# Hybrid attention kernel: attention A's rotation order, transfer issue, value products, and the placing of ternary weights and first weight casts

**Profiler page.** One profiled execution on the slowest core, in us unless ns is written; L12 is line 12 of the kernel. 1 busy time (PEld: TensorE's weight loads), 2 busy tenths in 40 slices (PEclk: granted clock), 3 DMA queues, 4 the chain that ended last, 5 costly groups with the idle time before them and its releaser, 6 DMA issues.

```text
span 286.0 us, 4946 instructions; the slowest of 8 cores (282.3 to 286.0 us)
## 1 busy us (share of the span) xinstructions
PE 259.3 (91%) x1709; PEld 216.9 (76%) x1709; DVE 205.1 (72%) x498; ACT 153.4 (54%) x318; POOL 141.7 (50%) x142
## 2 busy tenths in 40 slices
PE   7699999999977995998999997999979999898895
PEld 5478677456555784797999896898969989797684
DVE  6747889489367599735869969489596894946553
ACT  6463236367722344046857576365773758665242
POOL 8560199100002058645867496585876849161300
PEclk9979999599999999598899997799988999999998
DMA  6968997000016004300002203012030000000001
GB/s 148 287 216 120 124 122 87 1 5 2 3 45 248 2 0 165 129 2 0 3 0 86 81 0 128 1 59 108 3 128 0 2 1 2 0 0 2 0 3 37
DMA packets 7732, 16.83 MB, mean 59 GB/s; under 512 B 1276, under 2 KB 3804, under 8 KB 7708
## 3 DMA queue, kind: packets, MB, share of 16 engines
q1 hardware_dynamic: 6960, 15.42, 20.4%
q10 hardware_dynamic: 748, 1.10, 3.1%
HBM read 13.06 MB, written 0.26 MB: 47 GB/s over the span
## 4 chain that ended last, share of the span: by engine, by line
PE 50%; DVE 19%; issue 9%; DMA 6%; POOL 6%; ACT 5%; SPq 2%; ACTq 1%; DVEq 0%; POOLq 0%
PE psum L1150 9%; PE psum L1529 9%; PE psum L1379 5%; DMA ffn_raw<-in_w 4%; PE psum L1555 4%; PE psum L1161 4%; PE psum L1289 3%; PE psum L1238 3%; DVE kst L980 2%; PE psum L1264 2%; DMA qs<-mT 2%; PE psum L1391 2%; PE psum L1515 2%; DVE big_lo L929 2%; PE psum L1516 2%
## 5 line engine op out<-in xcount | busy, mean ns | idle before, releaser
L669 ACT ACTIVATE relu<-psum,bias,scale 128x256 f32<-128x256 f32 x64 | 31.8, 568 | 6.5 <-PE psum L1516 6.3
L430 POOL TENSOR_TENSOR w_lo<-w_raw,w_hi 128x512 fp32r<-128x512 f32 (+1 forms) x24 | 29.3, 1232 | 11.8 <-DVE w_hi L910 11.8
L1529 PE MATMUL psum<-attn,vsb 128*128 128x256 f32 x128 | 32.5, 399 | 0.0
L838 DVE CUSTOM_DVE_ANT_0 xn<-psum,maskrow 128x512 f32<-128x512 f32 (+1 forms) x64 | 27.3, 487 | 6.5 <-PE psum L1238 5.8
L973 DVE TENSOR_TENSOR attn<-relu 128x512 f32<-128x512 f32 x32 | 28.2, 886 | 4.4 <-ACT relu L669 4.4
L600 ACT ACTIVATE U<-psum 128x512 f32<-128x512 f32 (+1 forms) x48 | 22.3, 528 | 14.2 <-PE psum L1276 13.6
L1529 PEld LDWEIGHTS psum<-attn,vsb 128*128 128x128 f32 x128 | 24.7, 203 | 3.0
L465 POOL TENSOR_TENSOR kvinv<-kvss,expo 128x8 f32<-128x8 f32 x8 | 13.1, 1636 | 25.3 <-DVE kvss L1019 25.3
L371 POOL TENSOR_TENSOR varied<-mv,eps 128x2 f32<-128x2 f32 (+1 forms) x8 | 1.6, 203 | 44.6 <-DVE mv L771 44.6
L1264 PE MATMUL psum<-qs,ks 64*128 64x512 f32 (+1 forms) x64 | 21.8, 394 | 1.1 <-DMA qs<-mT 1.1
L1161 PE MATMUL psum<-woa_hi 128*128 128x512 f32 x79 | 22.6, 430 | 0.0
(11 more groups left out here) (215 smaller groups left out, 786.5 us busy)
## 6 DMA issues: line engine op xcount, KB each, us to landing
w_raw<-in_wb SPq DMA_DIRECT2D x8, 896.0 KB, 4.8
ffn_raw<-in_w SPq DMA_DIRECT2D x3, 768.0 KB, 12.0
qs<-U SPq DMA_DIRECT2D x12, 128.0 KB, 9.6
ks<-U ACTq DMA_DIRECT2D x8, 128.0 KB, 10.2
qw_raw<-in_wq SPq DMA_DIRECT2D x4, 256.0 KB, 5.0
U<-in_wqk SPq DMA_DIRECT2D x2, 384.0 KB, 6.5
xres<-in_x SPq DMA_DIRECT2D x2, 256.0 KB, 3.5
ks<-U SPq DMA_DIRECT2D x4, 128.0 KB, 12.3
```

The lines of the kernel that those rows point to most:

```text
L430: pool.tensor_tensor(w_lo[p % 2][:, at], w_raw[p % 2][:, at], w_hi[p % 2][:, at].bitcast(F32), ALU.subtract).then_inc(w_lo_set, 1)
L669: act.activation(relu[hh][:, j, :], bank[SIM_BANKS[j // 2]][:, (j % 2) * OWN:(j % 2 + 1) * OWN], ACT.Relu, bias=bias[p % 2][:, j, hh:hh + ...
L838: last = dve.tensor_tensor_reduce(masked[:, (3 * n + j) % 2, c:c + w], bank[to][:, c:c + w], maskrow[:, S - w:S], 1.0, -3.0e38, ALU.add, A ...
L1529: last = pe.matmul(bank[AGG_BANKS[hh]][:, 0:OWN], vsb[p % 2][:, j, hh, :], attn[hh][:, j, :], start=(j == 0), stop=(j == TB - 1))
```

**Timings so far.**

| | us |
|---|---|
| Time before, median of 3 runs (lowest, highest) | 288.27 (287.02, 288.41) |
| The profiled execution, its own time | 288.1 |
| Its span, slowest core (all cores) | 286.0 (282.3 to 286.0) |
| Mean granted TensorE clock, by core | 0.944 to 0.962 |
| TensorE matmuls busy, share of the span | 259.3, 91% |
| VectorE busy | 205.1, 72% |
| ScalarE busy | 153.4, 54% |
| GpSimd busy | 141.7, 50% |
| Chain that ended last: TensorE, VectorE, issue, DMA, GpSimd, ScalarE | 50%, 19%, 9%, 6%, 6%, 5% |

**Task.**

```python
x = x + attn_a(layernorm(x))      # 4 x 512 x 256, 16 heads of 16, causal softmax
x = x + ffn(layernorm(x))         # weights quantised to -1, 0, 1
x = x + attn_b(layernorm(x))      # 16 heads, keys of 64, values of 128
x = x + ffn(layernorm(x))         # the same ternary weights

# attention A (biases: none; _rope rotates the "geo" half of queries and keys)
q = concat([split(x @ Wq_sem.T), rope(split(x @ Wq_geo.T))])
k = concat([split(x @ Wk_sem.T), rope(split(x @ Wk_geo.T))])
scores = where(causal, q @ k.T / sqrt(16), -big)
out = (softmax(scores) @ split(x @ Wv.T)) @ Wo.T

# ffn
gamma = mean(abs(w)); quantize(w) = clip(round(w / (gamma + 1e-8)), -1, 1)
ffn(x) = (sigmoid(x @ quantize(w1).T) * (x @ quantize(w2).T)) @ quantize(w3).T

# attention B: normalised queries, keys and values, per head
attn = relu(1 - r * (1 - q @ k.T)) ** 2
out = tanh_norm(attn @ v) * tanh(silu(gates)) * exp(ls_hws) ; out @ Wo
```

**Modification.**

- `parts` (the split rotated projections) gets memory of its own instead of a slice of `U`.
- The rotation multiplies the plain part of group g+1 before it makes the low part of group g. ScalarE sums one weight matrix before each of the first three groups' high parts, instead of two before the first group.
- SyncE issues all six stack rows of a group, and the transfers of the row maxima `mT`; ScalarE issues none.
- The copy of the maxima stands between the second and third exponential of a step. `values` goes in three pieces over three steps, and for the last group in three pieces that each wait for one of the last head's exponentials; the loop has two steps less.
- All three `ternary` operations and the copy behind them stand ahead of `attended_low(0)`.
- The high parts of attention B's weights for the first two head pairs are cast on ScalarE behind attention A, no longer on VectorE inside the first feed-forward.
- `keep_warm(8, ...)` ahead of the scores becomes `keep_warm(4, ...)`.

```diff
         rot = U[:, 3584:5632].rearrange("p (u y t) -> p u y t", u=2, y=2)
-        parts = U[:, 5632:9728].rearrange("p (g a t) -> p g a t", g=NG, a=2)
         vg = sa("vg", [P, TB, H, 2 * DH])
...
         ks = sa("ks", [P, NG // 2, GH, S], F32R)
+        parts = sa("parts", [P, NG, 2, S])
         region.close()
...
                 stack_row(sp, g, 0, 0, 0)
+                stack_row(sp, g, 1, 0, 0)
                 stack_row(sp, g, 0, 2, 0)
+                stack_row(sp, g, 1, 1, 0)
                 sp.wait_ge(pj_lo, g + 1)
...
             sp.dma_start(headsum[:, :], consts[:, 3 * P + 2 * S:3 * P + 2 * S + 2]).then_inc(ls_in, 16)
+            for q in range(DIRECT, PIECES):
+                k, g = divmod(PIECE * q, GH)
+                sp.wait_ge(m_copied, q + 1)
+                sp.wait_ge(p1_red, 3 * PIECE * (q + 1))
+                at = RG * (k % 2) + KROWS
+                sp.dma_start(qs[at:at + MROWS, k // 2, g:g + PIECE, :].rearrange("p h t -> p (h t)").bitcast(F32),
+                             mT[:, :]).then_inc(m_in[q], 16)
...
             act.activation(woa_hi[:, :, :].rearrange("p k c -> p (k c)"), woa_raw, ACT.Copy).then_inc(wa_hi, 1)
-            for w in range(2):
-                sum_weights(w)
             for g in range(NG):
+                if g < 3:
+                    sum_weights(g)
                 act.wait_ge(pj_rot, g + 1)
                 act.activation(parts[:, g, 0].bitcast(F32R), rot[:, g % 2, 1], ACT.Copy).then_inc(pj_hi, 1)
-                act.wait_ge(pj_hi, g + 1)
-                stack_row(act, g, 1, 1, 0)
-                stack_row(act, g, 1, 0, 0)
-                if g == 1:
-                    sum_weights(2)
+            act.wait_ge(as_tot, 1)
+            act.activation(total[:, :], bank[TR_BANK][:, 0:3], ACT.Copy).then_inc(tot_out, 1)
             act.wait_ge(vg_pad, 2)
...
                                ACT.Copy).then_inc(v_out, 1)
-            act.wait_ge(as_tot, 1)
-            act.activation(total[:, :], bank[TR_BANK][:, 0:3], ACT.Copy).then_inc(tot_out, 1)
...
             def max_out(q):
-                k, g = divmod(PIECE * q, GH)
                 act.wait_ge(m_tr, q + 1)
...
                 act.activation(mT[:, :], bank[TR_BANK][0:MROWS * PIECE * TB, 0:P], ACT.Copy).then_inc(m_copied, 1)
-                act.wait_ge(m_copied, q + 1)
-                act.wait_ge(p1_red, 3 * PIECE * (q + 1))
-                at = RG * (k % 2) + KROWS
-                act.dma_start(qs[at:at + MROWS, k // 2, g:g + PIECE, :].rearrange("p h t -> p (h t)").bitcast(F32),
-                              mT[:, :]).then_inc(m_in[q], 16)
-            def exps(u):
+            def exps(u, pieces):
                 k, g = divmod(u, GH)
-                for j in range(3):
+                for j in pieces:
                     act.wait_ge(p2_mm, 3 * u + j + 1)
...
                             act.wait_ge(pv_mm, k - 1)
-                        elif k == 1:
-                            for q in range(NG):
-                                act.wait_ge(stack_in[q], STACKED)
-                        else:
+                        elif k == 0:
...
             for u in range(STEPS):
-                exps(u)
+                exps(u, (0, 1))
                 if u % 2 == 0 and u // 2 + 1 < PIECES:
                     max_out(u // 2 + 1)
-                if u % 4 == 1 and u >= 5:
-                    ot_out((u - 5) // 4)
+                exps(u, (2,))
+                if u % 4 == 2 and u >= 6:
+                    ot_out((u - 6) // 4)
                 if u == 14:
...
+            for p in range(2):
+                act.wait_ge(wb_in[p], 16)
+                act.activation(w_hi[p][:, :], w_raw[p][:, 0:KD * PW], ACT.Copy).then_inc(w_hi_set, 1)
+                act.activation(wo_hi[:, p].rearrange("p h c -> p (h c)"), w_raw[p][:, KD * PW:], ACT.Copy).then_inc(w_hi_set, 1)
+                if p == 0:
+                    act.wait_ge(qw_in, 16)
+                    act.activation(qw_hi[:, :], qw_raw[:, :], ACT.Copy).then_inc(qw_hi_set, 1)
...
-            for g in range(NG):
-                plain, swapped = (bank[i] for i in PJ_BANKS[g])
+            def rotate_plain(g):
                 dve.wait_ge(pj_mm, 2 * g + 1)
-                dve.tensor_tensor(rot[:, g % 2, 0], plain, trig[:, 0], ALU.mult).then_inc(pj_t, 1)
+                dve.tensor_tensor(rot[:, g % 2, 0], bank[PJ_BANKS[g][PLAIN]], trig[:, 0], ALU.mult).then_inc(pj_t, 1)
+            def rotate_swapped(g):
                 dve.wait_ge(pj_mm, 2 * g + 2)
-                dve.tensor_tensor(rot[:, g % 2, 1], swapped, trig[:, 1], ALU.mult).then_inc(pj_t, 1)
+                dve.tensor_tensor(rot[:, g % 2, 1], bank[PJ_BANKS[g][SWAPPED]], trig[:, 1], ALU.mult).then_inc(pj_t, 1)
                 dve.wait_ge(pj_t, 2 * g + 2)
                 dve.tensor_tensor(rot[:, g % 2, 1], rot[:, g % 2, 1], rot[:, g % 2, 0], ALU.add).then_inc(pj_rot, 1)
+            rotate_plain(0)
+            for g in range(NG):
+                rotate_swapped(g)
+                if g + 1 < NG:
+                    rotate_plain(g + 1)
                 dve.wait_ge(pj_hi, g + 1)
...
             normalise(1)
-            ternary(0)
-            attended_low(0)
-            ternary(1)
-            ternary(2)
+            for w in range(3):
+                ternary(w)
             dve.wait_ge(wq_set, 3)
             dve.tensor_copy(w12q[:, 0, :, FF:FP], w12q[:, 1, :, (NF - 1) * P:FF].bitcast(F32)).then_inc(wq_set, 1)
+            attended_low(0)
             normalise(2)
...
                 dve.wait_ge(wb_in[p % 2], 16 * (p // 2 + 1))
-                if p >= 2:
-                    dve.wait_ge(g_mm, p - 1)
-                    dve.wait_ge(kv_mm, 2 * (p - 1))
+                if p == 2:
+                    dve.wait_ge(w_hi_set, 4)
+                dve.wait_ge(g_mm, p - 1)
+                dve.wait_ge(kv_mm, 2 * (p - 1))
                 dve.tensor_copy(w_hi[p % 2][:, :], w_raw[p % 2][:, 0:KD * PW]).then_inc(w_hi_set, 1)
...
                     dve.wait_ge(qw_in, 16 * (p // 2 + 1))
-                    if p:
-                        dve.wait_ge(q_mm, p // 2)
+                    dve.wait_ge(q_mm, p // 2)
                     dve.tensor_copy(qw_hi[:, :], qw_raw[:, :]).then_inc(qw_hi_set, 1)
...
                         dve.memset(q_lo[f // 2][DK:P, :, :].bitcast(F32), 0.0).then_inc(q_zero, 1)
-                    if v == 0 and f in (2, 4):
-                        high_projections(f // 2 - 1)
-                        high_out(f // 2 - 1)
                 low(NF - 1)
...
             pe.wait_ge(wa_hi, 2)
-            keep_warm(8, P1_BANKS[-1][0])
+            keep_warm(4, P1_BANKS[-1][0])
...
-            def values(k, i):
-                pe.wait_ge(p2_exp, 3 * GH * (k + 1))
-                if i == 0 and k >= 1:
+            def values(k, jts, exps_done):
+                pe.wait_ge(p2_exp, exps_done)
+                if jts[0] == 0 and k >= 1:
                     pe.wait_ge(ot_copied, k)
-                for jt in (2 * i, 2 * i + 1):
+                for jt in jts:
                     w = S - jt * P
...
                         last = pe.matmul(bank[OT_BANK][2 * DH * g:2 * DH * (g + 1), jt * P:S], vg[:, jt, GH * k + g, :],
-                                         PT[:, k % 2, g, P2_AT[jt]:P2_AT[jt] + w], start=(jt == 0), stop=(jt == TB - 1),
+                                         PT[:, k % 2, g, P2_AT[jt]:P2_AT[jt] + w], start=(jt == 0), stop=(jt == 2),
                                          skip_group_check=True)
-                if i:
+                if jts[-1] == 2:
                     last.then_inc(pv_mm, 1)
...
-            for n in range(STEPS + LAG + 2):
-                if n in (12, 16, 20):
+            for n in range(STEPS + LAG):
+                if n in (12, 16):
                     transpose_values(n // GH - 3)
...
                     transpose_max(n // 2 - 1)
-                if n >= 8 and n % GH == 0:
-                    values(n // GH - 2, 0)
-                if n >= 9 and n % GH == 1:
-                    values(n // GH - 2, 1)
+                if n >= 2 * GH and n % GH < 3:
+                    values(n // GH - 2, ((0,), (1,), (3, 2))[n % GH], 3 * GH * (n // GH - 1))
                 if n == 18:
...
+            transpose_values(NG - 2)
+            for j, jts in enumerate(((0,), (1, 3), (2,))):
+                values(NG - 1, jts, 3 * (STEPS - 1) + j + 1)
             transpose_values(NG - 1)
```

**Estimate beforehand.** The prediction took the touched stretches of the chain of waits to be bound by something other than TensorE's throughput. Gains of 2 + 1 + 2.5 + 4 - 1 = 8.5 us gave 279.8 us, range 276.5 to 284.0.

**After the run.** New time over old: 1.020, so slower.

The changed kernel takes 294.37 us (median; 291.03 to 294.64) against 288.26 us before: ratio 1.020, 95% interval 1.012 to 1.029. It is slower. The profiled execution is the shortest of these, 291.03 us.

What follows compares the result with a forecast made beforehand.

Steps and rivals of the forecast that it cites:

- Transfers: Head steps of attention A: maxima issued from SyncE and copied before the third exponential shorten a loop passed three times; 1 us.
- The clock: Attention B: a denser start drops its granted clock from 0.96 to 0.87, adding up to 12 us (292 us); chance of slower 0.04.
- Start of attention A: Before the first score matmul: high parts about 2 us sooner, rotation overlapping ScalarE's copy, group 0's rows unshared; gain 2 us.
- End of attention A: Before the last normalisations: two ternary operations fit VectorE's earlier idle time, last values follow exponentials piecewise; 2.5 of some 3.5 us.
- Feed-forward: First feed-forward: without VectorE's casts ahead of what TensorE waits for, TensorE's own matmuls bound it; gain 4 us.
- the casts' new place: ScalarE gap of nearly 7 us; GpSimd's low parts move onto layernorm and first feed-forward tiles, can slow VectorE; minus 1 us.

**Why the prediction was wrong.**

I had forecast 279.8 us, a gain of 8.5 us. The kernel took 294.4 us. The main cause is in the transfers: with all 24 row transfers and the maxima issued by SyncE, and nothing else changed, the kernel before became 1.4% slower (0.6 to 2.2%), and with only that part taken back the changed kernel took 1.002 times the time of before. The parts where I had found the gain were partly real, and most of what they gave was lost again in the stages beside them.

**Transfers (priced at a gain of 1 us, as a shorter loop of head steps).** This is the step that failed. I counted the ScalarE time that issuing costs and never asked when the transfers land. Two things went unread. First, the row transfers fill the DMA engines from 22 to 48 us. In the changed kernel, with all of them on one queue, a 2 KB packet takes 277 to 283 ns instead of 256 to 264, and the last ends at 50.2 us instead of 47.8 (means of eight cores). Second, the first transfer of row maxima (`mT`, 8 KB), issued at about 47 us, is not reported as landed while the rows run: TensorE continues 0.8 to 1.2 us after the last row packet, whether `mT` is on SyncE's queue or alone on ScalarE's (23 cores of three kernels with one queue for the rows). Alone on ScalarE's queue, its own packets were through 1.3 to 1.7 us before the report. The page "DMA: Bandwidth & Descriptors" of the Trainium skill (Queues, rings and completion order) has this rule: the semaphore increment is a strongly ordered write, which lands only after every earlier write of that DMA engine, across its queues. The traces agree with it, in those 1.3 to 1.7 us against 0.4 to 0.5 on seven cores of the kernel before; they don't tell which earlier write was the last (see what stays open). So TensorE stands idle for 1.6 to 2.8 us, where seven of eight cores had waited 0.5 us or less. The loop itself became no shorter to speak of: behind the stretch, from the 24th to the 48th exponential, it takes 17.9 us instead of 18.0.

**The clock (my strongest way to slower, but in attention B).** Attention B kept its clock (0.97, against 0.96) and its length. The clock fell in attention A, in that wait or behind it: TensorE was at half clock from 49 to 54 us on, on all eight cores, where two of eight had it before. Twelve exponentials (the 12th to the 24th) took 13.5 us there instead of 9.5, which is twice what the mean core lost in all. With 14 unused matmuls put into the wait the clock stayed at full speed on all eight cores, and the twelve exponentials took 11.7 us instead of 13.5. The other 2.2 us against the 9.5 of before stand beside the late rows; in the mean of the cores 0.8 us of them are the added matmuls, which outlast the wait. The Trainium skill's page "TensorE: Matmul & The Clock Gate" (What's actually happening) says that "the default state is throttled, and activity releases the throttle"; that agrees with this experiment.

**Values in three pieces (not priced).** I saw them only at the end of attention A. In the middle they spread TensorE's work over three steps, and once the clock has fallen it stays down longer: of the 40 cores of five kernels with three pieces and no matmuls in the wait, 14 had a stretch of 13.7 to 27 us at half clock, beginning between 46 and 55 us (7 of 24 without the two profiles in which one die was over 1% longer than the other), and of the 32 cores of four kernels with two pieces none had one over 6.8 us there. Since the slowest of eight cores sets the time, a rare long stretch costs often: of all five executions of the changed kernel, four had a core at a mean clock of 0.922 or less, and of all ten with the values in two pieces and nothing else undone, two had one. The changed kernel with two pieces took 1.008 times the time of before, against 1.020. That is a difference of two ratios, measured on different occasions, and it is won by the slowest core alone: in the profiled executions the mean core took 287.4 us with two pieces and 286.7 with three.

**Start of attention A (priced at 2 us).** VectorE's idle time went, as I said: it no longer waits for ScalarE's sums. But the first score matmul waits for TensorE's own work and for the six rows of group 0. It came at 31.9 us instead of 31.5. Before, TensorE was busy up to that matmul on five of eight cores, and the other three waited 0.1 to 0.6 us for a row. On the profiled core:

```profile
29.04 2.11 PE L1161 MATMUL psum<-woa_hi 128*128 128x512 f32 x8
31.23 0.90 PE L1238 MATMUL psum<-ks,qs 64*128 64x512 f32 x4
```

After, with four of these unused matmuls less, seven cores wait 0.4 to 0.8 us for a row: the last of group 0, issued at 25.21 us on the profiled core, lands 7 us later. I had read waits of VectorE and of the weight load, and TensorE stood idle for 0.6 us at most; 2 us were never there to be won.

**End of attention A (priced at 2.5 us).** The ternary weights fit into the idle time and the last values follow the exponentials; the stage took 6.7 us instead of 7.7. The mechanism was right, and the size was 1.0 us. It holds only while the clock does: in the two kernels with this end and the values of the other groups in two pieces the clock fell to half between 72 and 83 us on 14 of 16 cores, and the stage took 7.9 and 8.1 us.

**Feed-forward (priced at 4 us) and the casts' new place (priced at minus 1 us).** The feed-forward took 17.2 us instead of 21.0, which is 3.8 us, close to the forecast. In the 26.5 us from 95 us on, the slowest core's clock rose from 0.87 to 0.94, and how much of the 3.8 us is the clock's is not separated. The price was 3.4 us: the layernorm ahead of it took 10.8 instead of 8.5 us, and the start of the feed-forward 3.4 instead of 2.3. GpSimd's low parts now begin in the middle of the layernorm. VectorE's normalisation of two tiles, before:

```profile
92.21 0.74 DVE L780 TENSOR_SCALAR xn<-xres,mv,rstd 128x256 f32<-128x256 f32 x2 [0.59 <-POOL rstd L373]
```

and after, with GpSimd's row and VectorE's next small operations:

```profile
96.16 3.26 POOL L440 TENSOR_TENSOR w_lo<-w_raw,w_hi 128x512 fp32r<-128x512 f32 x3
```

```profile
96.22 2.61 DVE L782 TENSOR_SCALAR xn<-xres,mv,rstd 128x256 f32<-128x256 f32 x2 [0.59 <-POOL rstd L383]
...
100.83 1.10 DVE L905 TENSOR_SCALAR head<-head 128x16 f32<-128x16 f32 x1
101.96 0.25 DVE L907 RECIPROCAL head<-head 128x16 f32<-128x16 f32 x1
102.25 0.91 DVE L909 TENSOR_SCALAR head<-head 128x16 f32<-128x16 f32 x1
103.07 1.33 DVE L910 TENSOR_TENSOR head<-head 128x16 f32<-128x16 f32 x1
104.33 0.68 DVE L947 TENSOR_TENSOR hid<-psum,fsig 128x512 f32<-128x512 f32 x1
```

The normalisation takes 2.61 us instead of 0.74. Three of the four operations on 16 elements, of 0.16 to 0.17 us before, take about as long as one GpSimd operation here (on the other cores 0.64 to 1.32 us, and the last of them still 0.16 us on two); the reciprocal stays at 0.25 us. The first hidden product stands right behind them. The Trainium skill's page "SBUF — State Buffer" (SBUF: two separate sides) says that the port pair which VectorE and GpSimd share is an exclusive lock, held for a whole instruction, where the VectorE operation is in a two-port mode or reads two inputs from SBUF. The trace agrees for the product of two inputs, with 0.17 us turned into 1.33. With the casts back on VectorE these stages together took 31.8 us, against 31.4: I had the sign and the place of this cost, at less than a third of its size.

**What stays open.** The transfers as a whole are shown to be the main cause, but not the share of each part. With the maxima alone given back to ScalarE the ratio was 1.015 (0.998 to 1.032), with two rows a group alone given back 1.011 (0.989 to 1.033), and in the latter TensorE still waited 1.0 to 2.1 us. What holds back the report of the small transfer is not separated either: besides the rows, one packet of 16 KB on the queue for instructions ran for 1.6 to 1.9 us, and on the 23 cores with one queue for the rows TensorE went on within 0.25 us of its end, while on three cores of the kernel before it went on 0.3 to 0.4 us ahead of that end. Nor is idle time in one wait a sure sign: with all transfers as before in the changed kernel, two cores waited 0.25 us for the maxima and 0.4 us for an exponential, and were then at half clock for 13.7 and 20.5 us, and one waited 0.9 us and kept its clock. Why packets take longer when all rows are on one queue isn't shown; of 48 cores with all rows on one queue, two had packets of 258 and 260 ns. In four of the 64 cores of kernels with four warming matmuls the clock fell at 31 to 34 us, and in none of the 16 with eight; fewer warming matmuls were not tried by themselves. With the loop as before, the rest of the change took 1.003 times the time of before (0.998 to 1.008): its shorter feed-forward is matched by the longer layernorm, by a stretch near 50 us on five cores and by one near 78 us on seven.

**What to carry to other kernels.**

When transfers move to another queue, read when they land, above all a small one that the next matmul waits for while large ones are in flight: here it cost more than the issue time that it saved. A wait of 2 us in a busy TensorE may be followed by several times as much at half clock, and with eight cores the unluckiest sets the time; so compare the spread of the cores, not one page. Work moved off a bottleneck takes its followers along: here the casts pulled GpSimd's work onto the layernorm, and gave back 3.4 of 3.8 us.

**What the hardware showed that I had not expected.**

- A transfer of 8 KB with a queue of its own did not complete until the rows on the other queue had drained: TensorE went on 0.9 to 1.2 us behind the last row packet, after waits of 1.6 to 2.6 us, and 1.3 to 1.7 us behind the last packet of the transfer itself.
- The same program at the same point had stretches at half clock from 3.4 to 27 us on cores of one chip; spans of one execution ran from 280.6 to 294.6 us.
- Three VectorE operations on 128x16 elements took 0.91 to 1.33 us on the profiled core beside GpSimd's subtractions, and 0.16 to 0.17 us without them, while a reciprocal of the same size took 0.25 us either way.
